# A new order of the matmul steps, and a TensorE loop of two channels, in a fused sine-add and filtered leaky-ReLU kernel

## The chip, the cores and the metric

The kernel runs on one core of a Trainium2 chip. The metric is the time of one execution on the device, in microseconds (us).

## The reference, cut to what matters

x is 2 images of 512 channels of 256x256 fp32. Each channel gets a sine pattern of its own added, is doubled in size with a 12-tap filter along columns and along rows, goes through a leaky ReLU, and is filtered and halved again:

```python
lin = jnp.einsum('oc,chw->ohw', W, coord) + b[:, None, None]
x = x + jnp.sin(lin)[None]
out = x + bias[None, :, None, None]
out = _sep_upfirdn(out, up_filter * 2, 2, 1, UP_PAD)        # 256x256 -> 512x512
out = jax.nn.leaky_relu(out, 0.2) * sqrt(2)
out = _sep_upfirdn(out, down_filter, 1, 2, DOWN_PAD)        # 512x512 -> 256x256
```

## The kernel before

All filtering is done on TensorE as products with banded matrices (up_band, down_band). One pass serves one image of one channel and is numbered m = 2c + n (channel c of 512, image n of 2). Its stages are:

- f: the sines of channel c, made once for both images (`sines`), copied out of PSUM to f_sb; GpSimd adds f_sb to x_raw and gives x_sum.
- a: rows stage up (`up_rows`), from x_sum into the two banks a_ps, copied to a_sb (bank 0 by ScalarE, bank 1 by VectorE).
- y: columns stage up (`up_cols`), from a_sb into the four banks y_ps, as two pairs. ScalarE multiplies a bank by the slope into `leak`, then VectorE takes the maximum into z.
- p: rows stage down (`down_rows`), from z into two banks p_ps, copied to p_rows by VectorE (`copy_p`).
- o: columns stage down (`down_cols`), from p_rows into the banks a_ps again, copied to o_out by ScalarE and stored.

Matmuls are 64x64 and run in four quarters of the array. Each stage has a step 0 and a step 1, and step 1 waits for step 0 of the same stage, so that the order puts a step of another stage between the two. `step_of` (L426) issues one step: 8 matmuls of the program for a or for a pair of y, 16 for p or o.

Every engine runs an order that is written out by hand in its own `slot`, one slot for each m. TensorE's slot m works on y of m, on a of m + 1, on p of m - 1 and on o of m - 2. Semaphores alone tie the engines together: p_copied, z_done, a0_copied, a1_copied, o_copied and f_copied count finished copies. The first three channels and the end are written out; the middle of each engine's program is a hardware loop of one channel, two slots, per turn (`pe.Fori(3, C - 1)`, L553, 508 turns). The bank pairs are shared: down_cols of m - 2 writes a_ps, so it must wait until a of m + 1 has been copied out of a_ps, and the sines share a pair of y_ps.

Of the kernel before, what the change touches and what calls it, by code (L numbers as in the profile page):

```python
# [6 lines left out]
def filtered_lrelu_kernel(nc, x, W, b, bias, up_filter, down_filter, out):  # L7
# [34 lines left out]
    ROWS = 3  # L42
    HALF = P // 2
# [5 lines left out]
    with ctx:  # L49
# [70 lines left out]
        p_part = sem("p_part")  # L120
        p_made = sem("p_made")
        p_copied = sem("p_copied")
# [13 lines left out]
        def _(sp):  # L136
# [46 lines left out]
            for n in range(2):  # L183
                sp.wait_ge(x_summed, n + 1)
                load_x(1, n)

            def step(c, more_rows, more_x, stores=True):

                if more_rows:
                    sp.wait_ge(f_made, c + 2)  # L190
                    load_f_rows(c + 2)
                for n in range(2):
                    if more_x:

                        sp.wait_ge(x_summed, 2 * c + n + 3)
                        load_x(c + 2, n)
                    if stores:

                        sp.wait_ge(o_copied, 2 * c + n - 1)
                        store(c - 1, n)  # L200

            step(0, True, True, stores=False)
            with sp.Fori(1, C - 2) as c:
                step(c, True, True)
            step(C - 2, False, False)
# [41 lines left out]
        @block.scalar  # L247
        def _(act):
            with act.Fori(0, CT) as t:
                act.wait_ge(angle_ready, t + 1)  # L250
                nc.scalar.activation(trig[:, bass.ds(t, 1), :, :].rearrange("p t q n -> p (t q) n"), angle[:, :, :],  # L251
                                     ACT.Sin).then_inc(trig_ready, 1)

            def copy_f(c):

                act.wait_ge(f_made, c + 1)
                reached(act, x_summed, 2 * c)
                for t in range(HT):
                    last = nc.scalar.copy(f_sb[:, t, :], y_ps[2 + t][:, 0:WID])  # L259
                last.then_inc(f_copied, 1)  # L260
# [20 lines left out]
            def slot(c, n, a_next=True, f_next=True, y=True, o=True):  # L281
                m = 2 * c + n
                if o:
                    copy_o(m - 3, 1 - n, 16 * (c - 2 + n))
                if y:
                    leaky(m, 0)
                    leaky(m, 1)
                if f_next and n == 0:
                    copy_f(c + 1)
                if a_next:  # L290
                    copy_a0(m + 1, 1 - n)
                if y:
                    leaky(m, 2)
                    leaky(m, 3)

            copy_f(0)
            copy_a0(0, 0)
            slot(0, 0, o=False)
            slot(0, 1, o=False)
            slot(1, 0, o=False)  # L300
            slot(1, 1)
            slot(2, 0)
            slot(2, 1)
            with act.Fori(3, C - 1) as c:
                slot(c, 0)
                slot(c, 1)
            slot(C - 1, 0, f_next=False)
            slot(C - 1, 1, a_next=False)
            slot(C, 0, a_next=False, f_next=False, y=False)
            slot(C, 1, a_next=False, y=False)  # L310
            copy_o(2 * C - 1, 1, 16 * (C - 1))

        @block.vector
        def _(dve):
# [75 lines left out]
            def copy_p(m, n):  # L390

                dve.wait_ge(p_made, m + 1)
                reached(dve, o_made, m - 1)
                for o in range(2):
                    nc.vector.tensor_copy(p_rows[n][:, 2 * o:2 * o + 2, :], p_ps[o][:, :, :]).then_inc(p_copied, 1)  # L395

            def slot(c, n, a_next=True, y=True, p=True):
                m = 2 * c + n
                if y:
                    leaky(m, n, 0)  # L400
                    leaky(m, n, 1)
                if a_next:
                    copy_a1(m + 1, 1 - n)
                if p:
                    copy_p(m - 1, 1 - n)
                if y:
                    leaky(m, n, 2)
                    leaky(m, n, 3)

            copy_a1(0, 0)  # L410
            slot(0, 0, p=False)
            slot(0, 1)
            with dve.Fori(1, C - 1) as c:
                slot(c, 0)
                slot(c, 1)
            slot(C - 1, 0)
            slot(C - 1, 1, a_next=False)
# [3 lines left out]
        def _(pe):  # L421
# [21 lines left out]
            def sines(c):  # L443

                pe.wait_ge(f_rows_loaded, 32 * c + 32)
                reached(pe, z_done, 8 * c - 8)
                pe.sem_inc(steps_begun, 1)
                for t in range(HT):
                    row = slice(t * HALF, (t + 1) * HALF)
                    for half in range(2):  # L450
                        col = t * P + half * HALF
                        last = nc.tensor.matmul(y_ps[2 + t][half * HALF:(half + 1) * HALF, 0:WID],  # L452
                                                f_rows[row, col:col + HALF], f_rows[row, H:H + WID],
                                                start=True, stop=True, skip_group_check=True)
                last.then_inc(f_made, 1)

            def up_rows(m, n, step):
                if step == 0:
                    pe.wait_ge(x_summed, m + 1)
                    reached(pe, o_copied, m - 3)  # L460
                    reached(pe, a0_copied, m)
                    reached(pe, a1_copied, m)
# [44 lines left out]
            def slot(c, n, a_next=True, f_next=True, y=True, p=True, o=True, f_done=None):  # L507
                m = 2 * c + n
                if y:
                    up_cols(m, n, 0, 0)  # L510
                if p:
                    down_rows(m - 1, 1 - n, 0, 0)
                if y:
                    up_cols(m, n, 0, 1)
                if p:
                    down_rows(m - 1, 1 - n, 0, 1)
                if f_next and n == 0:
                    sines(c + 1)
# [19 lines left out]
                if o:  # L538
                    down_cols(m - 2, n, 1)

            pe.wait_ge(bands_ready, 1)
            sines(0)
# [3 lines left out]
            slot(0, 0, p=False, o=False)  # L546
            slot(0, 1, o=False)
            slot(1, 0)
            slot(1, 1)
            slot(2, 0)  # L550
            slot(2, 1)
# [31 lines left out]
```

## Time and profile before

| | |
|---|---|
| median of 3 runs | 7002.31 us (7000.06 to 7007.19) |
| profiled execution | 6993.4 us, span 6991.6 us |
| TensorE matmuls, busy | 6483.0 us, 93% |
| VectorE, busy | 4605.4 us, 66% |
| ScalarE, busy | 3673.9 us, 53% |
| granted clock, mean | 0.998 |

The profiled execution is one of its own, and its span lies 1.8 us under its time. Busy is the share of the span in which an engine has at least one instruction at work. Time that the profile calls "issue" is idle time of an engine for which no other engine is named. The queue called q8 in the DMA part of the profile carries instructions from memory to an engine.

### The profile page before, as it was taken

What the parts mean: (1) busy time and instruction counts of PE and PEld (TensorE: products, weight loads), DVE (VectorE), ACT (ScalarE), POOL (GpSimd) and SP (SyncE); (2) the same over time, 40 slices, a digit from 0 to 9 for tenths busy, and PEclk for the clock granted to TensorE, in tenths of its full rate; (3) what the DMA queues carried; (4) which work ended last, traced back from release to release, by engine and by line L of the source; (5) the groups of instructions that cost most, each with busy time, mean ns of one, the idle gap of its engine ahead of it and who ended that gap; (6) DMA issues with size and microseconds to landing.
All of it is one profiled execution on the core that took longest, in us unless ns stands there. A gap on an engine that the chain in (4) does not pass through costs nothing.

```text
span 6991.6 us, 687072 instructions
## 1 busy us (share of the span) xinstructions
PE 6483.0 (93%) x299008; PEld 6084.8 (87%) x299008; DVE 4605.4 (66%) x7232; ACT 3673.9 (53%) x8200; POOL 1286.7 (18%) x1038
## 2 busy tenths in 40 slices
PE   5999999999999999999999999999999999999998
PEld 5888888888888888888888888888888888888888
DVE  5666666666666666666666666666666666666665
ACT  3555555555555555555555555555555555555554
POOL 1111111111111111111111111111111111111111
PEclk9999999999999999999999999999999999999999
DMA  2222222222222222222222222222222222222222
GB/s 64 79 79 79 78 79 79 79 79 79 79 79 79 79 79 79 79 79 79 79 79 79 79 79 79 79 79 79 79 79 79 79 79 79 79 79 79 79 79 70
DMA packets 568425, 546.87 MB, mean 78 GB/s; under 512 B 37968, under 2 KB 565328, under 8 KB 568400
## 3 DMA queue, kind: packets, MB, share of 16 engines
q1 hardware_dynamic: 568400, 546.47, 25.4%
q8 instruction: 23, 0.38, 0.0%
q14 instruction: 2, 0.02, 0.0%
HBM read 274.75 MB, written 271.58 MB: 78 GB/s over the span
## 4 chain that ended last, share of the span: by engine, by line
PE 93%; issue 7%; DVE 0%; ACT 0%; DMA 0%; SPq 0%; POOL 0%; DVEq 0%; ACTq 0%; POOLq 0%
PE a_ps L436 31%; PE y_ps L436 30%; PE p_ps L436 27%; PE y_ps L452 4%; DVE up_band L366 0%; DVE angle L345 0%; DVE angle L347 0%; DVE phase L337 0%; ACT trig L251 0%; DVE turns L341 0%; DVE turns L343 0%; DVE angle L349 0%; DVE down_band L368 0%; DMA bias_cols<-in_L_conv_bias_dram 0%; POOL x_sum L238 0%
## 5 line engine op out<-in xcount | busy, mean ns | idle before, releaser
L387 DVE SCALAR_TENSOR_TENSOR z<-y_ps,leak 128x512 f32<-128x512 f32 x4096 | 2639.8, 686 | 2064.8 <-ACT leak L272 2064.7
L272 ACT ACTIVATE leak<-y_ps 128x512 f32<-128x512 f32 x4096 | 2223.7, 595 | 2391.1 <-PE y_ps L436 2391.1
L436 PE MATMUL y_ps<-up_band,a_sb 64*64 64x138 f32 (+2 forms) x65536 | 2879.3, 284 | 203.2 <-issue 201.5
L436 PE MATMUL p_ps<-down_band,z 64*64 64x40 f32 (+1 forms) x131072 | 2692.9, 221 | 17.1 <-issue 16.4
L436 PEld LDWEIGHTS p_ps<-down_band,z 64*64 64x64 f32 x131072 | 2680.7, 135 | 18.7 <-issue 18.6
L238 POOL TENSOR_TENSOR x_sum<-x_raw,f_sb 128x512 f32<-128x512 f32 x1024 | 1280.1, 1270 | 5660.9 <-ACT f_sb L259 5659.1
L436 PEld LDWEIGHTS y_ps<-up_band,a_sb 64*64 64x64 f32 x65536 | 1959.8, 133 | 248.9 <-issue 248.8
L436 PEld LDWEIGHTS a_ps<-down_band,p_rows 64*64 64x64 f32 x65536 | 1272.8, 135 | 458.6 <-issue 458.6
L436 PE MATMUL a_ps<-down_band,p_rows 64*64 64x40 f32 (+1 forms) x65536 | 1361.1, 224 | 231.6 <-issue 230.3
L436 PE MATMUL a_ps<-up_band,x_sum 64*64 64x138 f32 (+2 forms) x32768 | 1436.1, 284 | 29.3 <-POOL x_sum L238 27.2
L395 DVE COPY p_rows<-p_ps 128x512 f32<-128x512 f32 x2048 | 1309.3, 681 | 10.8 <-PE p_ps L436 10.6
L436 PEld LDWEIGHTS a_ps<-up_band,x_sum 64*64 64x64 f32 x32768 | 977.4, 133 | 153.1 <-issue 150.3
L266 ACT COPY a_sb<-a_ps 128x512 f32<-128x512 f32 x1024 | 600.1, 586 | 869.5 <-PE a_ps L436 869.5
L380 DVE COPY a_sb<-a_ps 128x512 f32<-128x512 f32 x1024 | 708.2, 692 | 285.8 <-PE a_ps L436 249.5
L278 ACT COPY o_out<-a_ps 128x256 f32<-128x256 f32 x2048 | 672.7, 393 | 11.5 <-PE a_ps L436 11.5
L452 PE MATMUL y_ps<-f_rows 64*64 64x256 f32 x4096 | 340.4, 399 | 24.1 <-DVE up_band L370 24.1
L259 ACT COPY f_sb<-y_ps 128x256 f32<-128x256 f32 x1024 | 331.2, 375 | 2.0 <-PE y_ps L452 1.9
L452 PEld LDWEIGHTS y_ps<-f_rows 64*64 64x64 f32 x4096 | 121.8, 131 | 24.1 <-issue 24.1
L251 ACT ACT_TABLE_LOAD x4 | 5.1, 1283 | 40.9 <-DVE angle L349 40.9
L366 DVE SCALAR_TENSOR_TENSOR up_band<-up_ones,up_taps,up_band 128x268 f32<-128x268 f32 x11 | 5.5, 498 | 0.4
L337 DVE TENSOR_SCALAR phase<-coord,w_cols,b_cols 128x256 f32<-128x256 f32 x4 | 1.7, 428 | 6.1 <-ACT trig L251 6.0
L345 DVE SCALAR_TENSOR_TENSOR angle<-turns,phase 128x1024 f32<-128x1024 f32 x4 | 5.0, 1262 | 0.1
(25 smaller groups left out, 34.4 us busy)
## 6 DMA issues: line engine op xcount, KB each, us to landing
x_raw<-in_x_dram SPq DMA_DIRECT2D x1024, 256.0 KB, 2.7
out_dram<-o_out SPq DMA_DIRECT2D x1024, 256.0 KB, 2.2
f_rows<-trig_dram SPq DMA_DIRECT2D x1024, 6.0 KB
trig_dram<-trig SPq DMA_DIRECT2D x8, 256.0 KB, 2.4
trig_dram<-ones SPq DMA_DIRECT2D x4, 128.0 KB, 1.7
trig_dram<-bias_wide SPq DMA_DIRECT2D x4, 128.0 KB, 1.7
up_taps<-in_L_conv_up_filter_dram SPq DMA_DIRECT2D x1, 6.0 KB, 2.3
down_taps<-_L_conv_down_filter_dram SPq DMA_DIRECT2D x1, 6.0 KB, 2.4
```

The lines of the kernel that those rows point to most:

```text
L238: nc.gpsimd.tensor_tensor(x_sum[n][:, :, :], x_raw[n][:, :, :], f_sb[:, :, :], ALU.add).then_inc(x_summed, 1)
L251: nc.scalar.activation(trig[:, bass.ds(t, 1), :, :].rearrange("p t q n -> p (t q) n"), angle[:, :, :], ACT.Sin).then_inc(trig_ready, 1)
L259: last = nc.scalar.copy(f_sb[:, t, :], y_ps[2 + t][:, 0:WID])
L266: nc.scalar.copy(a_sb[n][:, 0, :], a_ps[0][:, :]).then_inc(a0_copied, 1)
L272: nc.scalar.mul(leak[i % 2][:, :], y_ps[i][:, :], SLOPE * GAIN).then_inc(leak_done, 1)
L278: last = nc.scalar.copy(o_out[n][:, t, :], a_ps[t][:, 0:WID])
L366: nc.vector.scalar_tensor_tensor(up_band[:, :], up_diag, up_taps[:, tap:tap + 1], up_band[:, :], ALU.mult, ALU.add)
L380: nc.vector.tensor_copy(a_sb[n][:, 1, :], a_ps[1][:, :]).then_inc(a1_copied, 1)
L387: nc.vector.scalar_tensor_tensor(z[n][:, i, :], y_ps[i][:, :], GAIN, leak[i % 2][:, :], ALU.mult, ALU.max).then_inc(z_done, 1)
L395: nc.vector.tensor_copy(p_rows[n][:, 2 * o:2 * o + 2, :], p_ps[o][:, :, :]).then_inc(p_copied, 1)
L436: last = nc.tensor.matmul(outs[o][half * HALF:(half + 1) * HALF, lo:hi], data[row, where[k], col:col + HALF], band[row, start:start + hi - ...
L452: last = nc.tensor.matmul(y_ps[2 + t][half * HALF:(half + 1) * HALF, 0:WID], f_rows[row, col:col + HALF], f_rows[row, H:H + WID], start=Tr ...
```

## The change

TensorE's slot has a new order. Both steps of a now come first, interleaved with the first pair of y; the four calls of down_rows, which took z in halves, become two calls of twice the size that wait for all four banks of z; the second pair of y, o and the sines follow. The matmuls are the same in number and kind. The copies of a and p are now each split between ScalarE (`copy_a0`, `copy_p0`) and VectorE (`copy_a1`, `copy_p1`); the copy of f goes from ScalarE to VectorE. f is made one channel further ahead (`sines(c + 2)` in slot (c, 1)), in the first pair of y_ps, and the load of its rows on SyncE's queue moves behind the other transfers of a channel. ScalarE copies o one slot earlier. TensorE's hardware loop takes two channels per turn (PE_CHANNELS) and starts at channel 2; the other engines' loops still take one.

```diff
+    PE_CHANNELS = 2
+    assert (C - 4) % PE_CHANNELS == 0
...
@@ -278,37 +274,39 @@
+            def copy_p0(m, n):
+
+                act.wait_ge(p_made, m + 1)
+                reached(act, o_made, m - 1)
+                nc.scalar.copy(p_rows[n][:, 0:2, :], p_ps[0][:, :, :]).then_inc(p0_copied, 1)
+
+            def slot(c, n, a_next=True, y=True, o=True, p=True):
                 m = 2 * c + n
-                if o:
-                    copy_o(m - 3, 1 - n, 16 * (c - 2 + n))
+                if a_next:
+                    copy_a0(m + 1, 1 - n)
                 if y:
                     leaky(m, 0)
                     leaky(m, 1)
-                if f_next and n == 0:
-                    copy_f(c + 1)
-                if a_next:
-                    copy_a0(m + 1, 1 - n)
+                if o:
+                    copy_o(m - 2, n, 16 * (c - 1))
                 if y:
                     leaky(m, 2)
                     leaky(m, 3)
-
-            copy_f(0)
+                if p:
+                    copy_p0(m - 1, 1 - n)
...
-            def copy_p(m, n):
+            def copy_p1(m, n):
 
                 dve.wait_ge(p_made, m + 1)
                 reached(dve, o_made, m - 1)
-                for o in range(2):
-                    nc.vector.tensor_copy(p_rows[n][:, 2 * o:2 * o + 2, :], p_ps[o][:, :, :]).then_inc(p_copied, 1)
-
-            def slot(c, n, a_next=True, y=True, p=True):
+                nc.vector.tensor_copy(p_rows[n][:, 2:4, :], p_ps[1][:, :, :]).then_inc(p1_copied, 1)
+
+            def copy_f(c):
+
+                dve.wait_ge(f_made, c + 1)
+                reached(dve, x_summed, 2 * c)
+                for t in range(HT):
+                    last = nc.vector.tensor_copy(f_sb[:, t, :], y_ps[t][:, 0:WID])
+                last.then_inc(f_copied, 1)
+
+            def slot(c, n, a_next=True, f_next=True, y=True, p=True):
                 m = 2 * c + n
+                if a_next:
+                    copy_a1(m + 1, 1 - n)
                 if y:
                     leaky(m, n, 0)
                     leaky(m, n, 1)
-                if a_next:
-                    copy_a1(m + 1, 1 - n)
-                if p:
-                    copy_p(m - 1, 1 - n)
+                if f_next and n == 1:
+                    copy_f(c + 2)
                 if y:
                     leaky(m, n, 2)
                     leaky(m, n, 3)
-
+                if p:
+                    copy_p1(m - 1, 1 - n)
...
-            def up_cols(m, n, pair, step, f_done=0):
+            def up_cols(m, n, pair, step, f_done=None):
+
+
                 outs = y_ps[2 * pair:2 * pair + 2]
                 if step == 0:
-                    if pair == 0:
-                        pe.wait_ge(a0_copied, m + 1)
-                        pe.wait_ge(a1_copied, m + 1)
-                    else:
+                    if f_done is not None:
                         pe.wait_ge(f_copied, f_done)
-                    reached(pe, z_done, 4 * m + 2 * pair - 2)
+                    elif pair == 0:
+                        reached(pe, z_done, 4 * m - 2)
...
-            def down_rows(m, n, late, step):
-
+            def down_rows(m, n, step):
                 if step == 0:
-                    pe.wait_ge(z_done, 4 * m + 2 * late + 2)
-                    if not late:
-                        reached(pe, p_copied, 2 * m)
-                if step or late:
-                    pe.wait_ge(p_part, 3 * m + 2 * late + step)
+                    pe.wait_ge(z_done, 4 * m + 4)
+                    reached(pe, p0_copied, m)
+                    reached(pe, p1_copied, m)
+                else:
+                    pe.wait_ge(p_half, m + 1)
                 for pair in range(2):
                     last = step_of([p_ps[o][:, pair, :] for o in range(2)], z[n], down_band, DN_SPAN, 2 * pair,
-                                   range(UT), (2 * late, 2 * late + 1), step, pair == 0)
-                last.then_inc(p_made if late and step else p_part, 1)
-
-            def down_cols(m, n, step):
+                                   range(UT), range(UT), step, pair == 0)
+                last.then_inc(p_made if step else p_half, 1)
+
+            def down_cols(m, n, step, a_done=None):
                 if step == 0:
-                    pe.wait_ge(p_copied, 2 * m + 2)
+
+                    if a_done is not None:
+                        pe.wait_ge(a0_copied, a_done)
+                        pe.wait_ge(a1_copied, a_done)
+                    else:
+                        pe.wait_ge(p0_copied, m + 1)
+                        pe.wait_ge(p1_copied, m + 1)
+                        pe.wait_ge(o_copied, m)
...
-            def slot(c, n, a_next=True, f_next=True, y=True, p=True, o=True, f_done=None):
+            def slot(c, n, a_next=True, f_next=True, y=True, p=True, o=True, f_before=True, first=False):
                 m = 2 * c + n
-                if y:
-                    up_cols(m, n, 0, 0)
-                if p:
-                    down_rows(m - 1, 1 - n, 0, 0)
+                if a_next:
+                    up_rows(m + 1, 1 - n, 0, first)
+                if y:
+                    up_cols(m, n, 0, 0, c + 2 if n == 0 and f_before else None)
+                if a_next:
+                    up_rows(m + 1, 1 - n, 1)
                 if y:
                     up_cols(m, n, 0, 1)
                 if p:
-                    down_rows(m - 1, 1 - n, 0, 1)
-                if f_next and n == 0:
-                    sines(c + 1)
-                if a_next:
-                    up_rows(m + 1, 1 - n, 0)
-                if p:
-                    down_rows(m - 1, 1 - n, 1, 0)
-                if a_next:
-                    up_rows(m + 1, 1 - n, 1)
-                if p:
-                    down_rows(m - 1, 1 - n, 1, 1)
-                if y:
-                    up_cols(m, n, 1, 0, c + 2 if f_done is None else f_done)
+                    down_rows(m - 1, 1 - n, 0)
                 if o:
-
-                    if a_next:
-                        pe.wait_ge(a0_copied, m + 2)
-                        pe.wait_ge(a1_copied, m + 2)
-                    reached(pe, o_copied, m - 2)
-                    down_cols(m - 2, n, 0)
-                if y:
-                    up_cols(m, n, 1, 1)
+                    down_cols(m - 2, n, 0, m + 2 if a_next else None)
+                if y:
+                    up_cols(m, n, 1, 0)
                 if o:
                     down_cols(m - 2, n, 1)
+                if f_next and n == 1:
+                    sines(c + 2, 4 * m + 2)
+                if y:
+                    up_cols(m, n, 1, 1)
+                if p:
+                    down_rows(m - 1, 1 - n, 1)
...
-            with pe.Fori(3, C - 1) as c:
-                slot(c, 0)
-                slot(c, 1)
-            slot(C - 1, 0, f_next=False, f_done=C)
-            slot(C - 1, 1, a_next=False, f_done=C)
+
+            with pe.Fori(2, C - 2, PE_CHANNELS) as c:
+                for k in range(PE_CHANNELS):
+                    slot(c + k, 0)
+                    slot(c + k, 1)
```

TensorE, inside the loop, between the two steps of a and the first step of o (L436 is `step_of` of before). Names are those of the tiles: a_ps<-up_band is a, y_ps is y, p_ps is p, a_ps<-down_band is o.

```order
L436 MATMUL a_ps<-up_band,x_sum 64x132 [waits a_half]
L436 MATMUL a_ps<-up_band,x_sum 64x132
L436 MATMUL a_ps<-up_band,x_sum 64x138 x4
L436 MATMUL a_ps<-up_band,x_sum 64x134 x2
L436 MATMUL p_ps<-down_band,z 64x40 [waits p_part]
...
L436 MATMUL y_ps<-up_band,a_sb 64x132 [waits f_copied,z_done]
...
L436 MATMUL a_ps<-down_band,p_rows 64x36 [waits p_copied,o_copied,a0_copied,a1_copied]
```

The same place after the change (L447 is `step_of`):

```order
L447 MATMUL a_ps<-up_band,x_sum 64x132 [waits a_half]
L447 MATMUL a_ps<-up_band,x_sum 64x132
L447 MATMUL a_ps<-up_band,x_sum 64x138 x4
L447 MATMUL a_ps<-up_band,x_sum 64x134 x2
L493 ISA
L447 MATMUL y_ps<-up_band,a_sb 64x132 [waits y_half]
...
L447 MATMUL p_ps<-down_band,z 64x36 [waits p1_copied,z_done,p0_copied]
...
L447 MATMUL a_ps<-down_band,p_rows 64x36 [waits a0_copied,a1_copied]
```

Between the second step of a and the first step of o stood one step of p and one of y; now there stand one of y and a p step of twice the size, and that p step waits for z and for the copies of the p before it.

VectorE, one slot inside its loop, before:

```order
L387 SCALAR_TENSOR_TENSOR z<-y_ps,leak 128x512 [waits p_made]
L384 REGISTER_ALU
L387 SCALAR_TENSOR_TENSOR z<-y_ps,leak 128x512 [waits leak_done]
L378 REGISTER_ALU
L131 ISA [waits a_made]
L380 COPY a_sb<-a_ps 128x512 [waits y_made]
L131 REGISTER_ALU [waits p_made]
L395 COPY p_rows<-p_ps 128x512 [waits o_made]
L395 COPY p_rows<-p_ps 128x512
L384 REGISTER_ALU
L387 SCALAR_TENSOR_TENSOR z<-y_ps,leak 128x512 [waits leak_done]
```

The end of a slot and the start of the next one, after:

```order
L382 REGISTER_ALU
L385 SCALAR_TENSOR_TENSOR z<-y_ps,leak 128x512 [waits leak_done]
L382 REGISTER_ALU
L385 SCALAR_TENSOR_TENSOR z<-y_ps,leak 128x512 [waits leak_done]
L134 REGISTER_ALU [waits p_made]
L392 COPY p_rows<-p_ps 128x512 [waits o_made]
L376 REGISTER_ALU
L134 ISA [waits a_made]
L378 COPY a_sb<-a_ps 128x512 [waits y_made]
L382 REGISTER_ALU
L385 SCALAR_TENSOR_TENSOR z<-y_ps,leak 128x512 [waits p_made,leak_done]
```

The copies of a and p stood between the two pairs of z; now one copy of p stands behind the second pair, and the copy of a behind it. In the built program TensorE's loop body holds 292 matmul instructions before and 584 after; with its waits, semaphore and register instructions, and each matmul counted as the four records that it leaves in the trace, that is 1,235 instructions before and 2,418 after. Outside the loop stand 1,168 matmuls before and after.

## Rows read from the trace of the kernel before

**Rows 1.** The page: span, busy times, instruction queue.

```profile
span 6991.6 us, 687072 instructions
PE 6483.0 (93%) x299008; PEld 6084.8 (87%) x299008; DVE 4605.4 (66%) x7232; ACT 3673.9 (53%) x8200; POOL 1286.7 (18%) x1038
q8 instruction: 23, 0.38, 0.0%
```

**Rows 2.** Ten turns of the loop: us, busy of PE, PEld, DVE, ACT, POOL, clock, DMA.

```profile
3002.68:3137.35 134.67, 126.32 (x5844) 118.66 (x5848) 89.42 (x141) 71.70 (x161) 24.99 (x20) 1.00 0.25 79
```

**Rows 3.** PE's timeline in the loop: start, us, what, count, idle before.

```profile
3006.04 0.71 PE L436 MATMUL a_ps<-up_band,x_sum 64*64 64x132 f32 x16
...
3006.97 0.71 PE L436 MATMUL y_ps<-up_band,a_sb 64*64 64x132 f32 x16
3007.91 0.67 PE L436 MATMUL a_ps<-down_band,p_rows 64*64 64x36 f32 x32 [0.23 <-issue]
3008.36 0.70 PE L436 MATMUL y_ps<-up_band,a_sb 64*64 64x132 f32 x16
3008.86 0.65 PE L436 MATMUL a_ps<-down_band,p_rows 64*64 64x36 f32 x32
3009.41 0.69 PE L436 MATMUL y_ps<-up_band,a_sb 64*64 64x132 f32 x16
...
3015.11 0.65 PE L436 MATMUL a_ps<-down_band,p_rows 64*64 64x36 f32 x32
3016.13 0.41 PE L436 MATMUL y_ps<-up_band,a_sb 64*64 64x132 f32 x5 [0.37 <-issue]
```

**Rows 4.** Timeline of ACT, DVE and one PE step, same turn.

```profile
3004.67 0.66 PE L452 MATMUL y_ps<-f_rows 64*64 64x256 f32 x8
3005.47 0.65 ACT L259 COPY f_sb<-y_ps 128x256 f32<-128x256 f32 x2
3006.91 0.69 DVE L380 COPY a_sb<-a_ps 128x512 f32<-128x512 f32 x1 [0.43 <-PE a_ps L436]
3007.52 1.28 DVE L395 COPY p_rows<-p_ps 128x512 f32<-128x512 f32 x2
3010.09 0.66 ACT L278 COPY o_out<-a_ps 128x256 f32<-128x256 f32 x2
3010.33 0.70 PE L436 MATMUL y_ps<-up_band,a_sb 64*64 64x132 f32 x16
3011.16 1.08 ACT L272 ACTIVATE leak<-y_ps 128x512 f32<-128x512 f32 x2 [0.41 <-PE y_ps L436]
3011.79 1.29 DVE L387 SCALAR_TENSOR_TENSOR z<-y_ps,leak 128x512 f32<-128x512 f32 x2 [0.75 <-ACT leak L272]
```

**Rows 5.** The chain that ended last, in the written-out start and the first turn.

```profile
63.47 1.60 issue
65.07 0.60 PE p_ps L436 x23
...
67.77 1.75 issue
69.52 0.72 PE y_ps L436 x14
...
131.97 2.05 issue
134.01 0.45 PE a_ps L436 x13
```

**Rows 6.** DMA queues in the windows 60:140, 67:131, 111.5:136.3 and 6955:6992.

```profile
q8 instruction: 17, 0.28, 1.5%
...
q8 instruction: 14, 0.23, 1.5%
...
q8 instruction: 6, 0.10, 1.9%
...
q8 instruction: 6, 0.10, 1.2%
```

**Rows 7.** Window between two of the stops of rows 5, columns as in rows 2.

```profile
69.50:72.75 3.25, 3.06 (x124) 2.85 (x124) 1.00 (x2) 1.30 (x3) 0.00 (x0) 1.00 0.03 5
```

More of the change, by code:

```diff
@@ L119, in filtered_lrelu_kernel @@
         z_done = sem("z_done")
-        p_part = sem("p_part")
+        p_half = sem("p_half")
         p_made = sem("p_made")
-        p_copied = sem("p_copied")
+        p0_copied = sem("p0_copied")
+        p1_copied = sem("p1_copied")
         o_half = sem("o_half")
@@ L185, in _ @@
                 load_x(1, n)
+            sp.wait_ge(f_made, 2)
+            load_f_rows(2)
             def step(c, more_rows, more_x, stores=True):
-                if more_rows:
-                    sp.wait_ge(f_made, c + 2)
-                    load_f_rows(c + 2)
                 for n in range(2):
@@ L200, in step @@
                         store(c - 1, n)
+                if more_rows:
+                    sp.wait_ge(f_made, c + 3)
+                    load_f_rows(c + 3)
             step(0, True, True, stores=False)
-            with sp.Fori(1, C - 2) as c:
+            with sp.Fori(1, C - 3) as c:
                 step(c, True, True)
+            step(C - 3, False, True)
             step(C - 2, False, False)
@@ L252, in _ @@
                                      ACT.Sin).then_inc(trig_ready, 1)
[L254 to L260, printed above, removed]
             def copy_a0(m, n):
@@ L279, in copy_o @@
                 last.then_inc(o_copied, 1)
-            def slot(c, n, a_next=True, f_next=True, y=True, o=True):
+            def copy_p0(m, n):
[3 more added lines that the diff above has]
+            def slot(c, n, a_next=True, y=True, o=True, p=True):
                 m = 2 * c + n
-                if o:
-                    copy_o(m - 3, 1 - n, 16 * (c - 2 + n))
+                if a_next:
+                    copy_a0(m + 1, 1 - n)
                 if y:
@@ L294, in slot @@
                     leaky(m, 3)
-            copy_f(0)
+                if p:
+                    copy_p0(m - 1, 1 - n)
             copy_a0(0, 0)
-            slot(0, 0, o=False)
+            slot(0, 0, o=False, p=False)
             slot(0, 1, o=False)
-            slot(1, 0, o=False)
+            slot(1, 0)
             slot(1, 1)
-            slot(2, 0)
-            slot(2, 1)
-            with act.Fori(3, C - 1) as c:
+            with act.Fori(2, C - 1) as c:
                 slot(c, 0)
                 slot(c, 1)
-            slot(C - 1, 0, f_next=False)
+            slot(C - 1, 0)
             slot(C - 1, 1, a_next=False)
-            slot(C, 0, a_next=False, f_next=False, y=False)
-            slot(C, 1, a_next=False, y=False)
-            copy_o(2 * C - 1, 1, 16 * (C - 1))
+            slot(C, 0, a_next=False, y=False)
+            slot(C, 1, a_next=False, y=False, p=False)
         @block.vector
@@ L408, in slot @@
                     leaky(m, n, 3)
+                if p:
+                    copy_p1(m - 1, 1 - n)
+            copy_f(0)
             copy_a1(0, 0)
+            copy_f(1)
             slot(0, 0, p=False)
             slot(0, 1)
-            with dve.Fori(1, C - 1) as c:
+            with dve.Fori(1, C - 2) as c:
                 slot(c, 0)
                 slot(c, 1)
+            slot(C - 2, 0)
+            slot(C - 2, 1, f_next=False)
             slot(C - 1, 0)
-            slot(C - 1, 1, a_next=False)
+            slot(C - 1, 1, a_next=False, f_next=False)
             slot(C, 0, a_next=False, y=False)
@@ L441, in step_of, with sines @@
                 return last
-            def sines(c):
+            def sines(c, z_from):
                 pe.wait_ge(f_rows_loaded, 32 * c + 32)
-                reached(pe, z_done, 8 * c - 8)
+                reached(pe, z_done, z_from)
                 pe.sem_inc(steps_begun, 1)
@@ L451, in sines @@
                         col = t * P + half * HALF
-                        last = nc.tensor.matmul(y_ps[2 + t][half * HALF:(half + 1) * HALF, 0:WID],
+                        last = nc.tensor.matmul(y_ps[t][half * HALF:(half + 1) * HALF, 0:WID],
                                                 f_rows[row, col:col + HALF], f_rows[row, H:H + WID],
@@ L455, in sines, with up_rows @@
                 last.then_inc(f_made, 1)
-            def up_rows(m, n, step):
+            def up_rows(m, n, step, first=False):
                 if step == 0:
@@ L460, in up_rows @@
                     reached(pe, o_copied, m - 3)
-                    reached(pe, a0_copied, m)
-                    reached(pe, a1_copied, m)
+                    if first:
+                        reached(pe, a0_copied, m)
+                        reached(pe, a1_copied, m)
                     step_of(a_ps, x_sum[n], up_band, UP_SPAN, 0, range(HT), range(HT), 0, True).then_inc(a_half, 1)
@@ L515, in slot @@
                 if p:
-                    down_rows(m - 1, 1 - n, 0, 1)
-                if f_next and n == 0:
-                    sines(c + 1)
-                if a_next:
-                    up_rows(m + 1, 1 - n, 0)
-                if p:
-                    down_rows(m - 1, 1 - n, 1, 0)
-                if a_next:
-                    up_rows(m + 1, 1 - n, 1)
-                if p:
-                    down_rows(m - 1, 1 - n, 1, 1)
+                    down_rows(m - 1, 1 - n, 0)
+                if o:
+                    down_cols(m - 2, n, 0, m + 2 if a_next else None)
                 if y:
-                    up_cols(m, n, 1, 0, c + 2 if f_done is None else f_done)
+                    up_cols(m, n, 1, 0)
                 if o:
-                    if a_next:
-                        pe.wait_ge(a0_copied, m + 2)
-                        pe.wait_ge(a1_copied, m + 2)
-                    reached(pe, o_copied, m - 2)
-                    down_cols(m - 2, n, 0)
+                    down_cols(m - 2, n, 1)
+                if f_next and n == 1:
+                    sines(c + 2, 4 * m + 2)
                 if y:
                     up_cols(m, n, 1, 1)
-                if o:
-                    down_cols(m - 2, n, 1)
+                if p:
+                    down_rows(m - 1, 1 - n, 1)
             pe.wait_ge(bands_ready, 1)
-            sines(0)
+            sines(0, 0)
             up_rows(0, 0, 0)
@@ L545, in _ @@
             pe.wait_ge(f_copied, 1)
-            slot(0, 0, p=False, o=False)
-            slot(0, 1, o=False)
-            slot(1, 0)
+            sines(1, 0)
+            slot(0, 0, p=False, o=False, first=True)
+            slot(0, 1, o=False, first=True)
+            slot(1, 0, first=True)
             slot(1, 1)
-            slot(2, 0)
-            slot(2, 1)
-            with pe.Fori(3, C - 1) as c:
-                slot(c, 0)
-                slot(c, 1)
-            slot(C - 1, 0, f_next=False, f_done=C)
-            slot(C - 1, 1, a_next=False, f_done=C)
+            with pe.Fori(2, C - 2, PE_CHANNELS) as c:
+                for k in range(PE_CHANNELS):
+                    slot(c + k, 0)
+                    slot(c + k, 1)
+            slot(C - 2, 0)
+            slot(C - 2, 1, f_next=False)
+            slot(C - 1, 0, f_next=False, f_before=False)
+            slot(C - 1, 1, a_next=False, f_next=False)
             slot(C, 0, a_next=False, f_next=False, y=False)
```

## The prediction

> **What bounds the kernel now.** I read the page first [rows 1]: TensorE (PE) holds 93% of the span in matmuls and 687,072 instructions go by, so the question is what stops PE. Second, a window of ten turns of its loop [rows 2]: 134.67 us, so 13.47 us a channel at a granted clock of 1.00. 508 turns make 6841 us; 150 us of the span lie outside. Third, PE's timeline [rows 3]. A step of y or a and a step of p or o behind it together take 0.93 us (3006.04 to 3006.97), an o step before a y step 0.45 (3007.91 to 3008.36). Two places cost more. From y's first step of pair 1 to the first step of o pass 0.94 us instead of 0.45: VectorE's copy of a ends at 3007.60 [rows 4] and o, which overwrites a_ps, starts 0.31 behind it. So about 0.48 us a slot are lost to the a copy. And from the last o step to the next y step pass 0.55 us inside a turn (3008.86 to 3009.41) but 1.02 across the turn's end (3015.11 to 3016.13): the turn's end costs 0.47 more.
>
> Fourth, the start and the end of the program, where the same instructions run for the first time. There the chain stands still in the middle of a step, between two matmuls that wait for no semaphore: 1.60, 1.75, 2.05 us of "issue" [rows 5]. The window between two such stops holds 124 matmul and 124 weight-load records [rows 7], 248 instructions besides a few semaphore ones that aren't counted. The instruction queue shows what they are: 17 packets in 60:140 with 0.28 MB, so 16 KB each, some 256 instructions of 64 bytes; 6 more at the end; and 17 + 6 are the 23 of the whole span [rows 1, 6]. So PE's code comes in blocks of about 256 instructions, and in all the turns between 140 and 6955 us not one is fetched: the loop body of 1,235 instructions, 4.8 blocks (6 packets in its first turn [rows 6]), stays on the chip. From the first restart at 65.07 to the one at 134.01 [rows 5] lie 15 blocks (a packet each; 14 of them in the 64 us of 67:131 [rows 6]): **4.60 us a block** while code is fetched, where a resident block takes 13.47 / 4.82 = 2.79.
>
> **The change, part by part.** Matmuls, copies and transfers are the same in number. The transfers move only within SyncE's queue: the load of f's rows now waits for f of a channel earlier, behind the loads of x and the stores, and is wanted a channel later, some 12 us for 6 KB; I cost it at nothing. GpSimd's adds get f a channel earlier and no longer wait on it late; also nothing.
>
> *The order.* I write the loop of after from the first step of o at 0. PE alone: y 0.45, second o 0.95 (0.45 and 0.50 [rows 3]), y 1.40, p of twice the size 1.87, next slot 2.80, its first four steps to 4.65, p 4.65, next o 5.57. Against that stands the chain of copies. A step shows to ScalarE 0.83 after its start (3010.33 to 3011.16), sines, and by my estimate an o step too, 0.80 (3004.67 to 3005.47) [rows 4]. o: 0.95 + 0.80 = 1.75, copied by ScalarE until 2.41 (0.66). That engine's next leaky, ready at 2.23, starts at 2.41; z follows 0.63 later (3011.16 to 3011.79) at 3.04, the second z 0.64 behind at 3.68, then VectorE's copy of p at 4.3 to 5.0 (a copy of this size is 0.69). The next p step waits for it: 5.0 + 0.31 = 5.29 instead of 4.65, and o comes at 5.29 + 0.92 = **6.21**. VectorE's copy of a, behind p's (0.61 from start to start [rows 4]), ends at 5.6, with 0.31 at 5.9: hidden behind the p step; if the p copy were done, it would bound instead and give 5.9. So the wait for a goes and one for p1_copied takes its place. In slots with sines the y step comes 0.55 later, the o copy no longer delays it, and the same chain gives 6.59; across the turn's end PE itself is as late (4.65 + 0.55 + 0.47 = 5.67, and 0.92), again 6.59. The second p step stands behind 2 y and o steps and waits for nothing. The cover of ScalarE's copies of o is thin: 0.17 us longer, and each us goes one for one into the slot.
>
> *Two channels a turn.* If the code stays on the chip: 6.21 + 6.59 + 6.21 + 6.59 = 25.6 us for two channels, against 26.9. Half of the turn's ends go, 254 x 0.47 = 119 us at most; here the wait for p covers the others.
>
> *The code.* The body is now 2,418 instructions, 9.45 blocks, touching 10 or 11. That PE keeps six blocks is what the trace shows (six fetched in the first turn [rows 6], none again); that it keeps 11 nothing shows. The cost is unknown and its bounds far apart: nothing if 11 fit, and if they don't, the price of code that runs for the first time, 4.60 us a block. A store that is filled in order and passed through in a circle larger than itself keeps nothing that is wanted next, so every block would be fetched in every turn: 10 entered in order and the one that the branch goes back to, 11 x 4.60 = 50.6 us a turn. 254 x 50.6 = 12,852; outside the loop stand the same 1,168 matmuls, so 150 less the 9 by which the first turn was slower (4.82 x 4.60 = 22.2 against 13.5), 141; and 1.8 us between the span and the time of the profiled execution, 6993.4, which itself lies 8.9 under the median. **12,995 us, say 13,000.** I take this end: the body is twice what is shown to stay, and fetched code is what the rows show beyond that.
>
> [...]
>
> **The rivals.**
> 1. *It fits, and the order pays.* 254 x 25.6 = 6,510, plus 141, plus 18 for a first turn at 9.45 x 4.60 = 43.5 us, plus 2: **6,670 us**, faster by 4.7%. For it: six blocks stay although they come one at a time, so nothing says where the store ends. Against it: no row of a body over 4.8 blocks. Its own range is 6,250 (no copy wait at all, 24 us a turn) to 6,850. It decides if the store holds 11 blocks.
> 2. *Part of the blocks stay.* If a block only pushes out one that lies at its place, three of eleven collide and six are fetched: five one ahead (4.60 - 2.79 = 1.8 each) and the branch's own, 4.6, in all 13.6 us on 25.6: 254 x 39.2 = 9,960, with 143 outside **10,100 us**. Against it: needs a store of just 8 and placement by address.
> 3. *The order doesn't do what it says.* The code fits, but VectorE's chain z, z, p, a is 0.33 us longer a slot than I make it (a late leaky, or z slower beside PE's traffic): the mean slot of 6.40 becomes 6.73, that of before, and the time stays **7,000**. From there on it is slower; the chain has no slack of its own.
>
> **How the numbers follow.** Chances: 0.57 for code fetched in every turn, 0.07 for part of it, 0.33 for rival 1, 0.03 for rival 3. The fetched case's own range is 11,200 (9.45 blocks x 4.60 = 43.5 us a turn, the branch free: 11,190) to 14,200 (one useless block ahead too, 55.2 us: 14,160). Its likeliest value is the forecast. No range on one side holds 8 in 10, so the range spans both: 6,500, below rival 1's value, to 13,600; outside lie the corners. Faster by over 0.2%, which is about what a measurement of this kernel can tell from no change, 0.34; within 0.2%, 0.01; slower 0.65.
>
> **What would show it.** Right: the instruction queue of the page at 2,400 to 3,100 packets instead of 23; in the chain of the middle of the span stops of 1 to 3 us in the middle of a step, every 256 instructions, and one of over 2 us at each turn's end; 45 to 55 us a turn; PE's busy share below 65%. Then the waits on copies vanish, since everything else has time. Wrong: 40 packets or fewer and 25 to 26 us a turn; then the order's steps can be read, with a wait of 0.6 us ahead of the p step and none ahead of o. A number of packets between, near 6 a turn, is rival 2. What makes the prediction wrong is a single number, how many blocks PE keeps.

## The result and the profile after

| | before | after |
|---|---|---|
| median | 7001.82 us (7000.06 to 7007.19, 4 runs) | 12,830.56 us (12,808.02 to 12,868.47, 4 runs) |
| ratio | | 1.8328 (95% interval 1.8282 to 1.8374) |
| profiled execution | 6993.4 us, span 6991.6 | 12,808.02 us, span 12,806.0 |

The kernel became 83% slower, by 5829 us. 13,000 us was forecast, in a range of 6,500 to 13,600. The lines of the page after that answer to [rows 1], with the granted clock of 40 slices:

```profile
span 12806.0 us, 674324 instructions
PE 8176.2 (64%) x299008; PEld 7601.6 (59%) x299008; DVE 4403.8 (34%) x7232; ACT 3935.5 (31%) x8200; POOL 1311.9 (10%) x1038
PEclk8888888888888888888888888888888888888888
q8 instruction: 3063, 50.18, 1.8%
```

The instruction queue carries 3,063 packets and 50.18 MB instead of 23 and 0.38. Spread over 254 turns that is 12.06 packets a turn; 3,048 of them make 12 in each, and 15 lie outside the loop. The number of matmuls is the same, but they are busy 1693 us longer: a part of the time PE runs at a lower granted clock, whose mean over the span is 0.838. The chain that ended last, in one turn's middle and at its end (start, us, what):

```profile
5043.13 1.51 issue
5044.64 0.50 PE y_ps L447 x10
...
5047.17 1.63 issue
5048.79 0.69 PE a_ps L447 x16
...
5051.73 2.66 issue
5054.39 0.32 PE p_ps L447 x5
...
5057.33 1.30 issue
5058.63 1.00 PE p_ps L447 x50
5059.63 5.01 issue
5064.64 0.70 PE a_ps L447 x4
5065.34 2.10 issue
5067.44 0.95 PE a_ps L447 x10
```

These are the stops of [rows 5], now in every turn. 5059.63 is the branch: in the 5.01 us the block that it goes back to is fetched (the queue has two packets in 5059.7:5064.6). Only a few matmuls (x4) at the end of that block belong to the loop, so a second stop of 2.10 us follows at once. From one restart to the next the profile has 256 instructions of PE. The loop's 2,418 lie in 11 blocks: 11 instructions in the first, nine full blocks, some 100 in the last. One whole turn in the windows view (columns as in rows 2):

```profile
5017.30:5067.40 50.10, 29.65 (x1168) 27.42 (x1168) 17.16 (x28) 15.26 (x32) 5.11 (x4) 0.91 0.15 46
```

1,168 matmul records, two channels, in 50.1 us, where ten channels took 134.67 before [rows 2].

### The profile page after: what moved, and what is told of

Same layout as the page of the kernel before. It is cut to its first block, busy times and chain, and to the rows that moved or that the text cites. A ratio compares the mean times of both kernels' runs of the same rounds, so it can differ in the third digit from the quotient of the medians.

```text
span 12806.0 us, 674324 instructions
## 1 busy us (share of the span) xinstructions
PE 8176.2 (64%) x299008; PEld 7601.6 (59%) x299008; DVE 4403.8 (34%) x7232; ACT 3935.5 (31%) x8200; POOL 1311.9 (10%) x1038
## 3 DMA queue, kind: packets, MB, share of 16 engines
q8 instruction: 3063, 50.18, 1.8%
## 4 chain that ended last, share of the span: by engine, by line
PE 63%; issue 36%; POOL 1%; DVE 1%; ACT 0%; DVEq 0%; POOLq 0%; DMA 0%; SPq 0%; ACTq 0%
PE a_ps L447 22%; PE p_ps L447 19%; PE y_ps L447 18%; PE y_ps L463 4%; POOL x_sum L242 1%; DVE f_sb L399 0%; DVE up_band L364 0%; DVE angle L343 0%; DVE angle L345 0%; DVE phase L335 0%; ACT trig L255 0%; DVEq L134 0%; DVE turns L339 0%; DVE turns L341 0%; DVE angle L347 0%
## 5 line engine op out<-in xcount | busy, mean ns | idle before, releaser
L447 PE MATMUL p_ps<-down_band,z 64*64 64x40 f32 (+1 forms) x131072 | 3028.7, 235 | 1653.7 <-issue 1650.2
L447 PE MATMUL y_ps<-up_band,a_sb 64*64 64x138 f32 (+2 forms) x65536 | 3757.7, 319 | 446.9 <-issue 446.0
L447 PEld LDWEIGHTS p_ps<-down_band,z 64*64 64x64 f32 x131072 | 2913.7, 147 | 1497.1 <-issue 1491.8
L447 PE MATMUL a_ps<-up_band,x_sum 64*64 64x138 f32 (+2 forms) x32768 | 2083.7, 329 | 2324.5 <-issue 2295.7
L447 PEld LDWEIGHTS y_ps<-up_band,a_sb 64*64 64x64 f32 x65536 | 2872.0, 157 | 529.5 <-issue 501.5
L447 PEld LDWEIGHTS a_ps<-up_band,x_sum 64*64 64x64 f32 x32768 | 1450.4, 158 | 2538.7 <-issue 2537.9
L447 PEld LDWEIGHTS a_ps<-down_band,p_rows 64*64 64x64 f32 x65536 | 1610.4, 157 | 328.1 <-issue 328.1
L447 PE MATMUL a_ps<-down_band,p_rows 64*64 64x40 f32 (+1 forms) x65536 | 1680.2, 244 | 4.8 <-issue 3.6
L399 DVE COPY f_sb<-y_ps 128x256 f32<-128x256 f32 x1024 | 386.6, 419 | 2214.9 <-PE y_ps L463 2212.2
L281 ACT COPY p_rows<-p_ps 128x512 f32<-128x512 f32 x1024 | 608.5, 594 | 533.4 <-PE p_ps L447 531.8
L392 DVE COPY p_rows<-p_ps 128x512 f32<-128x512 f32 x1024 | 699.4, 683 | 189.1 <-PE p_ps L447 188.9
```

Source lines behind the costliest of these rows:

```text
L281: nc.scalar.copy(p_rows[n][:, 0:2, :], p_ps[0][:, :, :]).then_inc(p0_copied, 1)
L392: nc.vector.tensor_copy(p_rows[n][:, 2:4, :], p_ps[1][:, :, :]).then_inc(p1_copied, 1)
L399: last = nc.vector.tensor_copy(f_sb[:, t, :], y_ps[t][:, 0:WID])
L447: last = nc.tensor.matmul(outs[o][half * HALF:(half + 1) * HALF, lo:hi], data[row, where[k], col:col + HALF], band[row, start:start + hi - ...
```

## The experiments

**e1: the new order, one channel a turn.**

```diff
-    PE_CHANNELS = 2
+    PE_CHANNELS = 1
```

> The new order with TensorE's loop taking one channel a turn instead of two; nothing else differs from the changed kernel. The body is then 1,210 instructions, 4.7 blocks. Theory A (the body of 2,418 is fetched anew in every turn, the order itself pays): the instruction queue falls from 3,063 packets to about 23, a turn takes 6.21 + 6.59 = 12.8 us as the prediction's chain has it, and 508 turns with 141 us outside give about 6,650 us. Theory B (the new order or its split copies are themselves slow, fetching only fills time that would be waited for anyway): it stays clearly above 7,002 us, towards 12,800, with waits on copies.

Measured: 6602.85 us (6539.93 to 6609.68, 4 runs), ratio 0.9401 (0.9354 to 0.9447) to before; 23 packets. One line separates 12,831 from 6,603 us. Theory B falls: the new order itself is faster than the old, by 6.0% (5.5 to 6.5). The timeline of PE, then ScalarE's copy of p and VectorE's copies of p and a from the same stretch:

```profile
3001.72 0.68 PE L447 MATMUL a_ps<-up_band,x_sum 64*64 64x132 f32 x15
3002.17 0.69 PE L447 MATMUL y_ps<-up_band,a_sb 64*64 64x132 f32 x16
3002.63 0.69 PE L447 MATMUL a_ps<-up_band,x_sum 64*64 64x132 f32 x16
3003.09 0.70 PE L447 MATMUL y_ps<-up_band,a_sb 64*64 64x132 f32 x16
3003.96 1.14 PE L447 MATMUL p_ps<-down_band,z 64*64 64x36 f32 x64 [0.17 <-issue]
3004.89 0.68 PE L447 MATMUL a_ps<-down_band,p_rows 64*64 64x36 f32 x32
3005.35 0.70 PE L447 MATMUL y_ps<-up_band,a_sb 64*64 64x132 f32 x16
...
3008.65 0.84 PE L447 MATMUL a_ps<-up_band,x_sum 64*64 64x132 f32 x14 [0.24 <-issue]
...
3011.61 0.22 PE L447 MATMUL a_ps<-down_band,p_rows 64*64 64x36 f32 x1
...
3017.67 0.68 PE L447 MATMUL a_ps<-down_band,p_rows 64*64 64x36 f32 x32
```

```profile
3002.13 0.62 ACT L281 COPY p_rows<-p_ps 128x512 f32<-128x512 f32 x1
3003.02 0.68 DVE L392 COPY p_rows<-p_ps 128x512 f32<-128x512 f32 x1
3003.62 0.68 DVE L378 COPY a_sb<-a_ps 128x512 f32<-128x512 f32 x1
```

The p step starts 0.87 us behind the y step instead of 0.47, and 0.26 behind the end of VectorE's copy of p (3003.70); the o step follows it without a stop, though it needs the copy of a, which ended at 3004.30. So the wait for a is gone and the wait for p1_copied stands in its place, as the prediction's chain said, with 0.40 us instead of 0.64, and only in one of a channel's two slots.

**e2: the old order, two channels a turn.**

```diff
-            with pe.Fori(3, C - 1) as c:
-                slot(c, 0)
-                slot(c, 1)
+            with pe.Fori(3, C - 1, 2) as c:
+                for k in range(2):
+                    slot(c + k, 0)
+                    slot(c + k, 1)
```

> The old order, with TensorE's loop taking two channels a turn; nothing else differs from the kernel before. The body doubles to about 2,470 instructions, 9.6 blocks. Theory A: the same fall as in the changed kernel, some 50 us a turn and 12,800 us (12,300 to 13,400), about 3,060 packets on the instruction queue. Theory B: it stays at 7,002 us, or gains up to 119 us from half as many turn ends.

Measured: 12,971.76 us, one run, with 2,815 packets, 11 a turn, where 3,060 were expected. The long loop alone makes the old order slow too, by 1.85 times. So e1 and e2 put the whole loss on the loop's length and none on the order. By its stops this loop, too, lies in 11 blocks (84 instructions, nine full blocks, 80), but no twelfth is fetched as after the change; why not stays open.

**e3: the changed kernel with `hint_back_edge=True` on TensorE's loop.**

```diff
-            with pe.Fori(2, C - 2, PE_CHANNELS) as c:
+            with nc.Fori(2, C - 2, PE_CHANNELS, engines=[mybir.EngineType.PE], hint_back_edge=True) as c:
```

> [...] Theory A: the 8.8 us between entering the last block and entering the second block of the next turn shrink by up to one block's fetch, 4.6 us, and the rest stays: 45 to 48 us a turn, 11,500 to 12,300 us, with 11 or 12 packets a turn as before. If instead the blocks themselves stayed and only the branch were dear, it would come out near 7,500 us.

Measured: 11,060.25 us, one run, 2,559 packets, 10 a turn: 43.0 us a turn instead of 50.0, two packets and 7 us less. More than was expected, and outside the range given. That up to one block's fetch, 4.6 us, goes from the turn's end was the author's estimate, and no run has the hint alone; the stops there fell from 7.11 us (5.01 and 2.10) to 3.14, with the hint and the loop's start changed together. The stops in the middle of the turn stay:

```profile
5029.99 1.04 issue
5031.03 1.02 PE p_ps L447 x56
5032.05 3.14 issue
5035.19 1.19 PE a_ps L447 x16
5036.38 0.91 PE y_ps L447 x16
...
5042.52 0.34 PE p_ps L447 x20
5042.86 0.39 issue
```

The chain of e3 at the turn's end: one stop of 3.14 us where the changed kernel has 5.01 and 2.10. But e3 differs from the changed kernel in a second way, which its diff doesn't show. From its restart at 5035.19 PE runs 237 matmul records up to the next stop, almost two full blocks (124 records each [rows 7]), where the changed kernel's first block held x4. So in e3 the loop starts at the start of a block, and its 2,419 instructions lie in 10 blocks instead of 11. One of the two packets, and the stop of 2.10 us, go by that; by the changed kernel's 4.5 us for each block that it touches, an estimate, 4.5 of the 7 us are due to the place of the loop's start and 2.5 to the hint. The other packet is, by the count, the block behind the loop. That the hint saves it isn't shown, as e2 goes without it too and has no hint. Nor does the trace show the block of the branch's target fetched ahead of the branch: in the turn shown the queue has no packet in 5029:5032.3 and one in 5032.3:5032.6, inside the stop.

**e4, e5 and e8: how many blocks PE keeps, and what one costs.** The loop of e1 with the same matmuls, laid over 8, 7 and 10 blocks: the loop starts at a block's start, and the marked places jump to the start of the next block.

```diff
-            with pe.Fori(2, C - 2, PE_CHANNELS) as c:
+            with nc.Fori(2, C - 2, PE_CHANNELS, engines=[mybir.EngineType.PE],
+                         head_slot={mybir.EngineType.PE: 0}) as c:
...
+            def new_block(n, place):
+                if (n, place) in SPREAD:
+                    pe.addr_align(256, max_nops=0)
...
+                new_block(n, 'p0')
                 if p:
                     down_rows(m - 1, 1 - n, 0)
+                new_block(n, 'o0')
...
+                new_block(n, 'p1')
                 if p:
                     down_rows(m - 1, 1 - n, 1)
```

e5 marks these places in the first slot and the start of the second (7 blocks), e4 those of both slots (8), e8 the second step of o besides (10).

> The one-channel loop of e1, its 1,210 instructions spread over 8 blocks instead of 5: the loop starts at a block's start, and jumps over empty places start each quarter of a slot at the next block's start. The work is the same. Theory A with a store of 8 blocks: 8 blocks stay if the block ahead isn't forced in, then about 23 packets and 12.9 to 13.3 us a turn, some 6,750 us; if the block asked for ahead pushes one out, each turn fetches 9 blocks, 9 x 4.6 = 41 us, some 21,000 us and over 4,500 packets. A store of 11 or more would give the first of the two and leave the changed kernel unexplained.

> As e4, but the 1,210 instructions of the one-channel loop lie in 7 blocks instead of 8 (the second slot is not spread). e4 fetched 9 blocks a turn: its 8 and the one behind them. Theory A1 (PE keeps 8 blocks, and the block asked for ahead takes one of the places): 7 + 1 = 8 stay, the queue carries fewer than 40 packets, a turn takes 12.7 to 13.2 us, 6,600 to 6,850 us. Theory A2 (it keeps 7 blocks, as the kernel before shows at least, 6 + 1): 8 blocks a turn are fetched, over 4,000 packets, and the time is 12,500 to 14,500 us.

> As e4, with the one-channel loop's instructions spread over 10 blocks instead of 8, so 11 packets a turn with the block ahead, over 5,500 in all. What a fetched block costs is asked here. Price A (a block takes 4.60 us whatever it holds, as the prediction had it): 11 x 4.6 = 50.6 us a turn, 25,800 us. Price B (3.2 us a block, e4's 28.8 us over 9 packets): 35 us, 18,000 us. Price C (fetching adds a fixed stop of 1.8 us a packet to the time that the resident loop takes: e4 28.8 - 12.7 = 16.1 us over 9, e3 17.7 over 10): 12.7 + 11 x 1.8 = 32.5 us, 16,650 us.

The spans and instruction queues of e5, e4 and e8 on their pages, in this order:

```profile
span 6636.3 us, 676865 instructions
...
q8 instruction: 24, 0.39, 0.0%
```

```profile
span 14755.5 us, 678389 instructions
...
q8 instruction: 4589, 75.19, 2.2%
```

```profile
span 18152.8 us, 679405 instructions
...
q8 instruction: 5605, 91.83, 2.1%
```

7 blocks: 6638.43 us, nothing is fetched again. 8 blocks: 14,757.31 us and 9.0 packets a turn, by their number the 8 and the one behind them. 10 blocks: 18,154.57 us and 11.0 packets a turn. (One run each.) One block more than fits costs 8.1 ms, and the jump has no middle: at 8 blocks all 8 are fetched in every turn. So a loop of 7 blocks stays and one of 8 doesn't. That the block behind the loop is kept besides shows at the end of e5's loop:

```profile
6586.05 0.93 PE p_ps L447 x62
6586.98 0.60 PE a_ps L447 x16
...
6590.97 0.34 PE a_ps L447 x20
6591.31 1.22 issue
...
q8 instruction: 1, 0.02, 0.9%
```

The loop ends at 6586.98. 194 matmul records follow before the first stop, with their weight loads 388 instructions, more than a block, so PE went through the block behind the loop and stopped for the one after it. The queue carried no packet in 200:6586 and one in 6586:6592.5 (the last line above), the one that the stop waited for. The block behind the loop had been there all along: e5's 7 blocks and this one stay (24 packets), e4's 8 and the one behind them don't (4,589). So PE keeps 8 blocks, 8 x 256 = 2,048 instructions, and the block asked for ahead counts as one of them. That is theory A1 of e5. Which block goes when a new one comes isn't shown: passed in a circle, a store that drops the block fetched first and one that drops the block longest unused look the same. The crossing of a block took 4.58 us a block in the changed kernel, against 2.79 resident in the kernel before.

The price that e4 expected is wrong: 28.8 us a turn for 9 packets, 3.2 each, not 4.6. e8 asked for it, and 35.5 us for 11 packets, again 3.2, is price B. By the blocks that the loop touches it is 3.6 in both (28.8 / 8 and 35.5 / 10). These blocks hold some 150 (e4) and 120 (e8) instructions of the loop on average; in the changed kernel, where nine of 11 are full, it is 50.0 / 12 = 4.2 a packet and 50.0 / 11 = 4.5 a block touched. A full block costs more than a part of one (4.5 us against 3.6 for each touched), but how the price follows from what it holds stays open. Price C, a fixed stop on top of the resident time, gave 16,650 and falls.

**e6: e1 with both copies of p on VectorE.**

```diff
+                nc.vector.tensor_copy(p_rows[n][:, 0:2, :], p_ps[0][:, :, :]).then_inc(p0_copied, 1)
                 nc.vector.tensor_copy(p_rows[n][:, 2:4, :], p_ps[1][:, :, :]).then_inc(p1_copied, 1)
```

ScalarE's copy_p0 goes.

> e1 with both copies of p on VectorE, as in the kernel before, instead of one on ScalarE. By the prediction's chain (z, z, p, and the p step of the next slot waits for it) the second copy adds 0.64 us ahead of the p step of every slot in which that step already waits. e1's trace shows this wait once a channel, 0.40 us, and the other slot with some slack: so 0.64 to 1.1 us a channel more, 6,930 to 7,150 us. If the split of the copies does nothing, it stays at 6,603 us.

Measured: 7084.72 us (7083.50 to 7085.55, 4 runs), ratio 1.0118 (1.0102 to 1.0135). The view of waits in 3000:3500 names the place:

```profile
PE p_ps L440 <- DVE p_rows L385: 31.3, 36, 0.9
```

The new order without the split of p's copies is 1.2% slower than the old kernel; this split is worth 482 us (7084.72 less 6602.85). The chain z, z, p, p step bounds a slot, as the prediction had it.

**e7: e1 with both copies of p on ScalarE.**

```diff
                 nc.scalar.copy(p_rows[n][:, 0:2, :], p_ps[0][:, :, :]).then_inc(p0_copied, 1)
+                nc.scalar.copy(p_rows[n][:, 2:4, :], p_ps[1][:, :, :]).then_inc(p1_copied, 1)
```

VectorE's copy_p1 goes.

> e1 with both copies of p on ScalarE. ScalarE's copy of p ends at 3002.75 in e1's trace and VectorE's at 3003.70, 0.26 us ahead of the p step. A second copy of 0.59 us on ScalarE would end at 3003.34, so the wait of 0.40 us once a channel goes: 508 x 0.36 to 0.40, about 6,410 us (6,380 to 6,450). ScalarE's copy of a then starts at most 0.1 us later. If something else bounds the slot by then, the gain is smaller; if ScalarE's own order is the bound, it becomes slower than 6,603 us.

Measured: 6415.81 us (6413.29 to 6418.17, 4 runs), ratio 0.9162 (0.9147 to 0.9177). ScalarE and PE in its timeline:

```profile
3005.51 0.62 ACT L281 COPY p_rows<-p_ps 128x512 f32<-128x512 f32 x1
3005.98 0.65 ACT L282 COPY p_rows<-p_ps 128x512 f32<-128x512 f32 x1
...
3006.47 0.70 PE L440 MATMUL y_ps<-up_band,a_sb 64*64 64x132 f32 x16
...
3006.93 1.11 PE L440 MATMUL p_ps<-down_band,z 64*64 64x36 f32 x62
```

The second copy ends at 3006.63 and the p step follows the y step after 0.46 us: the wait is gone. PE's matmuls are busy for 97% of this span; what is left between them is the stop of 0.24 us at the turn's end. e7 is the fastest version, 8.4% below the kernel before.

## Why the prediction was right

- **What bounds PE's code.** The step on which all hung, that a body of 9.45 blocks doesn't stay and that then every block is fetched in every turn, was right: 3,063 packets (forecast 2,400 to 3,100), stops in the middle of steps, PE 64% busy (forecast below 65%). e1 and e2 show it from both sides. The trace of before couldn't tell 8 blocks from 11; e4 and e5 do. So the chance of 0.57 was the author's estimate, and the size that it needed only e4 and e5 have shown. That the store is filled in order, by which the sum puts 11 fetches in a turn, no run shows; the runs showed every touched block fetched in every turn: 12 packets for 11 blocks here, 11 for 11 in e2, 10 for 10 in e3, 9 for 8 in e4, 11 for 10 in e8. And the range of 6,500 to 13,600 held rival 1's time as well, so what tests the mechanism is the forecast and the packets, not the range.
- **The size of the term.** 11 x 4.60 = 50.6 us a turn was forecast, 50.0 measured (12,830.56 less the 143 put outside the turns, over 254). By its parts: from the restart at 5017.39 to the one at 5058.63 nine blocks pass in order, 4.58 us each, and the rest of the turn, the branch with its two stops, takes 8.8, where two fetches in series were put at 9.2. What isn't as described: 12 packets a turn, not 11. The twelfth is, by the count, the useless block behind the loop, as the loop touches 11; it is fetched beside the target and not ahead of it (two packets between 5059.7 and 5064.6, and a stop of 5.01 us instead of two of 4.60). It is luck that 4.60 fitted so well: it was read where full blocks run, and nine of the 11 are full; e4 and e8 show that it isn't a constant.
- **Rival 1, the order.** It was put at 6,670 us if the code fits. (254 x 25.6 is 6,502 and not 6,510, so its sum comes to 6,660.) e1, the order without the long loop, gives 6,603, where 6,650 was expected of it: 12.7 us a channel against 12.8. The closeness is in part luck. From first o step to first o step the slot that waits took 6.06 us (3011.61 to 3017.67) where 6.21 was put, and the slot with the sines and the turn's end 6.72 (3004.89 to 3011.61) where 6.59 was put; at 3335 us of the same run they took 6.00 and 6.57. The term that was too large is the wait ahead of the p step, 0.40 us once a channel and not 0.64; the chain behind it (z, z, VectorE's copy of p) is confirmed by e6 and e7, which moved it by one copy each way, to 7,085 and 6,416.
- **Rival 2, a part stays.** Ruled out: the changed kernel fetches 12 blocks a turn and touches 11, and between 7 and 8 blocks the packets go from 24 to 4,589, 9.0 a turn; nothing stays. Its store of 8 filled by address was assumed: e4 and e5 show the 8, and no run shows a placement by address.
- **Rival 3, the order gains nothing.** Ruled out by e1; e6 shows how near it was, a single copy of 0.68 us on the wrong engine.
- **The clock.** The prediction didn't have it. Behind some of the stops PE's steps take twice as long for a while. In the changed kernel the granted clock is 0.50 behind the branch's stops, in the turn shown 4.32 and 2.10 us (first line below), and 1.00 across a stop of 1.44 us in the middle of that turn (second line), as behind one of 2.66 us (1.00 in 5054.39:5057.33). The block behind those stops took 6.21 us (5017.39 to 5023.60), the eight behind it 4.38 on average, so by an estimate the clock costs some 2 us a turn. In e4 it is 0.50 behind a stop of 2.67 us (third line), and the chain shows steps of 0.91 us there instead of 0.46. It came into the forecast unnamed, since the 4.60 us a block were read from stretches that hold such phases too: 0.76 in 88.75:95.90 of the kernel before, behind a stop of 3.00 us.

```profile
5017.39:5020.40 3.01, 3.01 (x55) 3.01 (x59) 0.00 (x0) 0.00 (x0) 0.00 (x0) 0.50 0.00 0
5023.60:5030.68 7.08, 5.64 (x248) 5.31 (x247) 2.62 (x4) 2.88 (x7) 0.00 (x0) 1.00 0.27 79
5001.47:5005.30 3.83, 3.83 (x73) 3.83 (x76) 0.67 (x1) 0.58 (x1) 0.68 (x1) 0.50 0.03 9
```

## What to carry to other kernels

Count the instructions of a hardware loop's body before unrolling it: here one fp32 matmul leaves four (two matmul records and two of weight loads), and the TensorE bodies that with the block behind them took more than 8 blocks of 256 cost 3.6 to 4.6 us in every turn for each block touched, against 0.5 us of turn end saved. Which blocks it touches depends on where it starts: the same loop lay in 11 blocks and, in e3, in 10. The count of the instruction queue tells it at a glance (3,063 packets against 23), and the written-out start of the kernel, where code runs for the first time, showed the price of full blocks in advance (4.60 us, then 4.58 measured in the loop). And judge a new order without the unrolling that comes with it: this one was worth 6%, and 8.4% with the copies of p on the engine that is free when they are due.

## What the runs showed of the hardware that was not expected

- The block behind the loop takes one of the 8 places: 8 blocks of loop code don't stay (9.0 packets a turn), 7 do (24 in all).
- The price of a fetched block depends on how much of it runs: 3.6 us for each block touched at 120 to 150 instructions, 4.5 where nine of 11 are full, though a resident full block runs in 2.8.
- With `hint_back_edge=True`, and the loop's start at a block's start, the changed kernel is 1770 us faster, 14%, yet far from making up for the fetching. The two weren't run apart.
- With stops every few us the mean granted clock falls from 0.998 to 0.838 in the changed kernel and to 0.642 in e8, where the 299,008 matmuls are busy for 10,691 us instead of the 6,316 of e1, which has the same order.
